# Expert tiles of a mixture-of-experts layer: first layer turned with streamed weights, second layer as three products of split operands, 71 tiles instead of 72

## The edit

- w2 of all experts is now resident from the stage before, and it is split: w2_high is the fp32r rounding (ScalarE, eight copies of 2048 columns inside the router's loop over windows), and w2_low the remainder (GpSimd, eight subtractions).
- w1 is no longer resident. SyncE loads the 1 MB of the tile's expert for each tile into one of two buffers, which lie in the space of the residual x (already stored by then). Load t waits until hidden_layer(t-2) is done.
- hidden_layer takes 128x128 blocks of w1 as weights and the turned rows as 128 moving columns (16 fp32 products), so that the hidden values come out turned already; turn_hidden and its VectorE copies are gone.
- ScalarE computes Silu twice per half, once rounded to fp32r (hid_high) and once in fp32; VectorE subtracts to hid_low. output_layer has 24 fp32r products with 256 moving columns: high by high, low by high, high by low.
- y has two PSUM buffers. The order on TensorE is now hidden_layer(t), turn_rows(t+1), output_layer(t-1). GpSimd's order stays; a gather now waits on the gate's pick (share_ready) instead of rT_ready.
- 71 tiles.

```diff
-TILES += TILES % 2
+PAIRS = TILES // 2
+HALF = HID // 2
...
             @block.gpsimd
             def _(pool):
+                for f in range(FC):
+                    pool.wait_ge(high_ready, f + 1)
+                    nc.gpsimd.tensor_tensor(w2_low[:, f, :].bitcast(F32R), w2_low[:, f, :], w2_high[:, f, :], ALU.subtract).then_inc(low_ready, 1)
...
                 for b in range(WINDOWS):
+                    if b % 4 == 0:
+                        nc.scalar.copy(w2_high[:, b // 4, :], w2_low[:, b // 4, :]).then_inc(high_ready, 1)
...
+                def load_w1(i, k):
+                    t = 2 * i + k
+                    e = sp.value_load(tile_off[0:1, bass.ds(t, 1)], min_val=0, max_val=EXPERTS - 1)
+                    wait(sp, h_full, 2 * t - 2)
+                    sp.dma_start(w1[:, k, :, :], w["w1"][:, :, bass.ds(e * HID, HID)]).then_inc(w1_loaded[k], 16)
...
                 def gather(t):
-                    if t >= 2:
-                        pool.wait_ge(rT_ready, t - 1)
+                    wait(pool, share_ready, t - 1)
...
                     for half in range(2):
-                        if k:
-                            pe.wait_ge(h_ready, 2 * t + half - 1)
-                        for c in range(DC):
-                            mm = nc.tensor.matmul(h_ps[half][:], rowsT[:, k % 2, c, :], w1[:, c, bass.ds(e * HID + half * 512, 512)], start=(c == 0), stop=(c == DC - 1))
+                        wait(pe, h_ready, 2 * t + half - 1)
+                        for f in range(4):
+                            for c in range(DC):
+                                at = half * HALF + f * P
+                                mm = nc.tensor.matmul(h_ps[half][:, f * P:(f + 1) * P], w1[:, k % 2, c, at:at + P], rowsT[:, k % 2, c, :],
+                                                      start=(c == 0), stop=(c == DC - 1))
...
                     for f in range(FC):
                         if f % 4 == 0:
-                            pe.wait_ge(hT_ready, 2 * t + f // 4 + 1)
-                        mm = nc.tensor.matmul(y_ps[:], hidT[:, f, :], w2[:, f, bass.ds(e * D, D)], start=(f == 0), stop=(f == FC - 1))
+                            pe.wait_ge(hid_ready, 2 * t + f // 4 + 1)
+                        at = bass.ds(e * D, D)
+                        for n, (h, v) in enumerate(((hid_high, w2_high[:, f, at]), (hid_low, w2_high[:, f, at]), (hid_high, w2_low[:, f, at].bitcast(F32R)))):
+                            mm = nc.tensor.matmul(y_ps[k % 2][:], h[:, k % 2, f, :], v, start=(f == 0 and n == 0), stop=(f == FC - 1 and n == 2))
                     mm.then_inc(y_full, 1)
...
-                def tile(i, k, first=False):
+                def tile(i, k, more):
                     hidden_layer(i, k)
-                    output_layer(i, k - 1, first)
-                    turn_rows(i, k + 1)
-                    turn_hidden(i, k)
+                    if more:
+                        turn_rows(i, k + 1)
+                    output_layer(i, k - 1)
...
                     for half in range(2):
                         act.wait_ge(h_full, 2 * t + half + 1)
+                        nc.scalar.activation(high, h_ps[half][:], ACT.Silu)
+                        wait(act, hid_ready, 2 * t + half - 1)
+                        nc.scalar.activation(hid[:, half, :], h_ps[half][:], ACT.Silu).then_inc(h_ready, 1)
...
+                def low_hidden(i, k):
+                    t = 2 * i + k
+                    for half in range(2):
+                        dve.wait_ge(h_ready, 2 * t + half + 1)
+                        nc.vector.tensor_tensor(low, hid[:, half, :], high, ALU.subtract).then_inc(hid_ready, 1)
```

More of the change, by code:

```diff
@@ L1080, with moe_blocks @@
 TILES = (WINDOWS * P * TOPK + EXPERTS * (P - 1)) // P
-TILES += TILES % 2
+PAIRS = TILES // 2
+HALF = HID // 2
 ROW = D + EXPERTS
 LIST_BUFS = 3
-def moe_blocks(nc, core, w, loads, w1_loads, out):
+def moe_blocks(nc, core, w, loads, w2_loads, out):
     local = ExitStack()
@@ L1102, in moe_blocks @@
         sums = out.rearrange("b p d -> (b p) d")
-        w1, w2 = w["w1"], sb("w2", [P, FC, EXPERTS * D])
-        w2_loads = Loads(core, "moe_w2")
-        w2_loads.add_parts(w2, w["w2"])
+        w2_low, w2_high = w["w2"], sb("w2_high", [P, FC, EXPERTS * D], F32R)
         take, put = sb("take", [P, TILES], U32), sb("put", [P, TILES], U32)
-        chosen = sb("chosen", [P, TILES, EXPERTS])
-        out_set = sem("out_set")
+        chosen_space = sb("chosen", [P, TILES + 1, EXPERTS])
+        chosen = chosen_space[:, 0:TILES, :]
+        out_set, high_ready, low_ready = sem("out_set"), sem("high_ready"), sem("low_ready")
         tile_off = sb("tile_off", [P, TILES], I32)
@@ L1123, in moe_blocks @@
             prob, t8 = (rsb(n, shape) for n in ("prob", "t8"))
-            spans = chosen[:].rearrange("p t e -> p (t e)")
+            spans = chosen_space[:].rearrange("p t e -> p (t e)")
             per = WINDOWS * EXPERTS
@@ L1157, in _ @@
                 sp.dma_start(out[WINDOWS], core.x[:, 0, :]).then_inc(out_set, 16)
-                w2_loads.start(sp)
                 sp.wait_ge(table_ready, 1)
@@ L1201, in _ @@
             def _(act):
+                w2_loads.wait(act)
                 for b in range(WINDOWS):
+                    if b % 4 == 0:
+                        nc.scalar.copy(w2_high[:, b // 4, :], w2_low[:, b // 4, :]).then_inc(high_ready, 1)
                     act.wait_ge(xT_full, b + 1)
@@ L1339, in _ @@
                 tiles8 = [P, TILES, EXPERTS]
-                v.tensor_tensor(over[:], a[:].unsqueeze(1).broadcast_to(tiles8), w["tile_no"][:, 0:TILES].unsqueeze(2).broadcast_to(tiles8), ALU.is_le).then_inc(step, 1)
+                v.tensor_tensor(over, a[:].unsqueeze(1).broadcast_to(tiles8), w["tile_no"][:, 0:TILES].unsqueeze(2).broadcast_to(tiles8), ALU.is_le).then_inc(step, 1)
                 dve.wait_ge(step, done + 1)
-                v.tensor_reduce(of_tile, over[:], AX.X, ALU.add).then_inc(step, 1)
+                v.tensor_reduce(of_tile, over, AX.X, ALU.add).then_inc(step, 1)
                 dve.wait_ge(step, done + 2)
@@ L1348, in _ @@
                 dve.wait_ge(step, done + 4)
-                v.tensor_tensor(chosen[:], of_tile.unsqueeze(2).broadcast_to(tiles8), w["falling"][:].unsqueeze(1).broadcast_to(tiles8), ALU.is_equal)
+                v.tensor_tensor(chosen, of_tile.unsqueeze(2).broadcast_to(tiles8), w["falling"][:].unsqueeze(1).broadcast_to(tiles8), ALU.is_equal)
                 dve.wait_ge(list_added, WINDOWS * TOPK)
@@ L1368, in moe_blocks @@
             rows, rowsT = tsb("rows", [P, 2, ROW]), tsb("rowsT", [P, 2, DC, P])
-            hid, hidT = tsb("hid", [P, HID]), tsb("hidT", [P, FC, P])
+            w1 = core.x[:].rearrange("p b d -> p (b d)")[:, 0:2 * DC * HID].rearrange("p (k c h) -> p k c h", k=2, c=DC)
+            hid = tsb("hid", [P, 2, HALF])
+            hid_high, hid_low = tsb("hid_high", [P, 2, FC, P], F32R), tsb("hid_low", [P, 2, FC, P], F32R)
             res = tsb("res", [P, 2, D])
             rT_ps = tpsum("rT", [P, DC, P])
-            h_ps = [tpsum(f"h{i}", [P, 512]) for i in range(2)]
-            hT_ps = [tpsum(f"hT{i}", [P, 4, P]) for i in range(2)]
-            y_ps = tpsum("y", [P, D])
+            h_ps = [tpsum(f"h{i}", [P, HALF]) for i in range(2)]
+            y_ps = [tpsum(f"y{i}", [P, D]) for i in range(2)]
             loaded = [sem(f"rows_loaded{i}") for i in range(2)]
+            w1_loaded = [sem(f"w1_loaded{i}") for i in range(2)]
             stored = [sem(f"rows_stored{i}") for i in range(2)]
@@ L1378, in moe_blocks, with wait, pairs, _ @@
             rT_full, rT_ready, h_full, h_ready = sem("rT_full"), sem("rT_ready"), sem("h_full"), sem("h_ready")
-            hT_full, hT_ready, y_full, y_ready = sem("hT_full"), sem("hT_ready"), sem("y_full"), sem("y_ready")
+            hid_ready, y_full, y_ready = sem("hid_ready"), sem("y_full"), sem("y_ready")
             block = tiles.enter_context(nc.Block())
-            PAIRS = TILES // 2
+            def wait(eng, of, count):
+                if not isinstance(count, int) or count > 0:
+                    eng.wait_ge(of, count)
+            def pairs(eng, body):
+                body(0, 1, True)
+                body(0, 2, True)
+                with eng.Fori(1, PAIRS - 1) as i:
+                    body(i, 1, True)
+                    body(i, 2, True)
+                body(PAIRS - 1, 1, True)
+                body(PAIRS - 1, 2, False)
+            @block.sync
+            def _(sp):
+                def load_w1(i, k):
[3 more added lines that the diff above has]
+                    sp.dma_start(w1[:, k, :, :], w["w1"][:, :, bass.ds(e * HID, HID)]).then_inc(w1_loaded[k], 16)
+                sp.wait_ge(out_set, 32)
+                load_w1(0, 0)
+                load_w1(0, 1)
+                with sp.Fori(1, PAIRS) as i:
+                    load_w1(i, 0)
+                    load_w1(i, 1)
+                load_w1(PAIRS, 0)
             @block.gpsimd
@@ L1400, in _ @@
```

(79 more changed lines are left out.)

## What the kernel has to compute

```python
# x: [32*128 tokens, 256]; w1: [8, 1024, 256]; w2: [8, 256, 1024]; TOPK = 2
probs = softmax(layernorm(x) @ router_w.T)
top_w, top_idx = top_k(probs, 2); top_w = softmax(top_w)
combine = sum(one_hot(top_idx, 8) * top_w[..., None], axis=1)
h = silu(einsum('td,efd->tef', xf, w1))
y = einsum('tef,edf->ted', h, w2) * expert_scale[None, :, None]
x = x + einsum('te,ted->td', combine, y)
```

## Where the time went without the edit

| | before |
|---|---|
| time, median of 3 runs | 3099.46 us (3098.52 to 3099.89) |
| profiled execution: its time, its span | 3094.36 us, 3092.5 us |
| mean granted TensorE clock | 0.955 |
| TensorE busy in the span | 2743.0 us (89%) |
| steady tiles, 2560 to 2800 us: TensorE busy | 229.79 of 240 us |
| same stretch: VectorE, ScalarE, GpSimd busy | 62.89, 33.38, 72.24 us |
| same stretch: granted clock, DMA busy share, rate | 1.00, 0.20, 31 GB/s |

### Its profile

One profiled execution on the slowest core, in us unless ns is written; L12 is line 12 of the kernel. 1 busy time (PEld: TensorE's weight loads), 2 busy tenths in 40 slices (PEclk: granted clock), 3 DMA queues, 4 the chain that ended last, 5 costly groups with the idle time before them and its releaser, 6 DMA issues. The chain is left out here.

```text
span 3092.5 us, 49836 instructions
## 1 busy us (share of the span) xinstructions
PE 2743.0 (89%) x15780; PEld 1875.2 (61%) x15781; DVE 1538.0 (50%) x3354; ACT 1168.5 (38%) x4438; POOL 904.5 (29%) x928
## 2 busy tenths in 40 slices
PE   6888879889889979999999997988888699999998
PEld 3555545545468767777776775444446566666665
DVE  5556566666653335444545445767774522222222
ACT  3344446565642224333443334656554011111111
POOL 2343333243322202221222112323321533333332
PEclk8989989999999989999999999999997599999999
DMA  4000000000000010000000003000005211111111
GB/s 161 0 0 0 0 21 11 20 10 10 10 1 0 0 31 1 0 0 0 0 0 0 0 0 129 21 15 8 8 8 162 65 32 31 31 31 31 31 31 26
DMA packets 60189, 72.43 MB, mean 23 GB/s; under 512 B 13408, under 2 KB 52192, under 8 KB 59616
## 3 DMA queue, kind: packets, MB, share of 16 engines
q0 software_dynamic: 16000, 27.57, 4.6%
q1 hardware_dynamic: 44128, 44.09, 4.4%
HBM read 53.55 MB, written 18.09 MB: 23 GB/s over the span
## 5 line engine op out<-in xcount | busy, mean ns | idle before, releaser
L648 ACT ACTIVATE l1a_probs<-l1a_score,l1a_negmax 128x144 f32<-128x144 f32 x512 | 187.1, 383 | 336.1 <-DVE l1a_negmax L783 336.1
L1428 PE MATMUL tile_h<-moe_w,tile_rowsT 128*128 x576 | 267.8, 608 | 26.3 <-DVE tile_rowsT L1498 26.0
L1482 ACT ACTIVATE tile_hid<-tile_h 128x512 f32<-128x512 f32 x144 | 86.0, 597 | 531.5 <-PE tile_h L1428 531.5
L1450 PE MATMUL tile_y<-moe_w,tile_hidT 128*128 x1152 | 260.5, 379 | 0.6 <-DVE tile_hidT L1506 0.6
L1513 DVE TENSOR_SCALAR tile_res<-tile_y,tile_share 128x256 f32<-128x256 f32 x72 | 34.8, 484 | 452.4 <-PE tile_y L1450 452.4
L1450 PEld LDWEIGHTS tile_y<-moe_w,tile_hidT 128*128 128x128 f32 x1152 | 219.1, 190 | 60.6 <-issue 34.8
L1400 POOL DMA_INDIRECT out<-tile_res,moe_put x72 | 114.3, 1588 | 418.4 <-DVE tile_res L1513 418.4
L400 POOL TENSOR_TENSOR l1x_probs<-l1x_probs,l1x_rinv 128x512 f32<-128x512 f32 x128 | 133.1, 1040 | 299.5 <-DVE l1x_rinv L797 299.5
L398 POOL TENSOR_TENSOR l1a_mem_probs<-l1a_probs,l1a_rinv 128x64 f32<-128x64 f32 x128 | 37.4, 292 | 612.5 <-DVE l1a_rinv L799 612.3
L648 ACT ACTIVATE l1x_probs<-l1x_score,l1x_negmax 128x128 f32<-128x128 f32 x512 | 180.5, 375 | 91.7 <-DVE l1x_negmax L783 91.7
L648 ACT ACTIVATE l0x_probs<-l0x_score,l0x_negmax 128x128 f32<-128x128 f32 x512 | 180.5, 375 | 90.2 <-DVE l0x_negmax L783 90.0
(11 more groups left out here) (302 smaller groups left out, 6779.8 us busy)
## 6 DMA issues: line engine op xcount, KB each, us to landing
moe_w<-in_moe_w POOLq DMA_DIRECT2D x8, 1024.0 KB, 14.6
moe_w<-in_moe_w SPq DMA_DIRECT2D x8, 1024.0 KB, 12.8
moe_table<-route_xn SPq DMA_DIRECT2D x1, 4224.0 KB, 14.2
l0x_ctx<-in_ctx SPq DMA_DIRECT2D x8, 512.0 KB, 3.7
l1x_ctx<-in_ctx SPq DMA_DIRECT2D x8, 512.0 KB, 3.7
out<-x_res SPq DMA_DIRECT2D x1, 4096.0 KB, 14.2
x_res<-in_x SPq DMA_DIRECT2D x1, 3584.0 KB, 16.3
l0x_mask_words<-in_key_mask SPq DMA_DIRECT2D x8, 256.0 KB, 3.8
```

The lines of the kernel that those rows point to most:

```text
L648: nc.scalar.activation(probs[:, s % held, n, :], score[s % ring][:, n, 0:keys], ACT.Exp, bias=negmax[:, s % held, n:n + 1], accum_out=rsum ...
L1428: mm = nc.tensor.matmul(h_ps[half][:], rowsT[:, k % 2, c, :], w1[:, c, bass.ds(e * HID + half * 512, 512)], start=(c == 0), stop=(c == DC ...
L1450: mm = nc.tensor.matmul(y_ps[:], hidT[:, f, :], w2[:, f, bass.ds(e * D, D)], start=(f == 0), stop=(f == FC - 1))
L1482: nc.scalar.activation(hid[:, half * 512:(half + 1) * 512], h_ps[half][:], ACT.Silu).then_inc(h_ready, 1)
```

## On the chip

The edit cost 5.7% of the run time.

| | before | changed |
|---|---|---|
| time, median | 3098.99 us (4 runs, 3097.49 to 3099.89) | 3274.55 us (4 runs, 3265.11 to 3286.29) |
| ratio | | 1.0569, 95% interval 1.0524 to 1.0614: slower |
| profiled execution: its time, its span | 3094.36 us, 3092.5 us | 3283.41 us, 3281.6 us |
| mean granted TensorE clock | 0.955 | 0.917 |
| first gather issued, first result of a tile on VectorE | 2457.3, 2476.1 us | 2472.7, 2492.8 us |

The first result comes 16.7 us later, the steps take 170.8 us more, the tail 1.6 us: together the 189.1 us of the two spans. A step took 8.55 us and now takes 11.1.

A forecast was written before the change was run, and what follows sets the result against it. The prediction took a scatter-gather loop through GpSimd as the bound: 68 steps of 8.9 us, some 23 us more, less about 12 for tiles, plus 4 to 8 for the router: about 17 more, 3117 us, range 3080 to 3165.

The forecast's parts named there:

- The main cause: Tile loop: turning next rows before the output layer makes gather t+3, behind scatter t, a loop through GpSimd, 8.8 us.
- The step that failed: Sum for one loop turn: 0.80, scatter 1.59, gap 0.30, landing 2.8, wake-up and turning 0.4, output layer 2.9: 8.8 us.
- scatter and gap: GpSimd in the loop: scatter 1.59 us, then a gap of 0.30 to the gather.
- gather to turning: Gather issue to turning of rows: landing 2.8 us plus part of 0.4 for wake-up and turning; tabled as 3.0.
- turning to the first output product: TensorE between turning rows and output layer: part of the 0.4 us for wake-up and turning; tabled as 0.2.
- first output product to the result: Output layer on TensorE: 24 split products starting 0.12 us apart, 2.9 us.
- the wait of almost 2 us: TensorE in every tile: only the hidden layer is left to do while the gather runs, so it waits.
- the weight stream: Per-tile weight load, starting as the gather is landing: may add 0.1 or 0.2 us; turn taken as 8.9.
- The router: Stage before the tiles: pays for rounding copies on ScalarE, partly in its idle time, 4 to 8 us more.
- ScalarE's rounding copies: Router: about 2 us each, from 1.48 us for 1536 columns elsewhere.
- The rival named in the prediction: Tile loop: gather lands before TensorE needs it, loop runs at 7.0 us, ending near 2990 us; chance of faster 0.21.
- TensorE's own work: Tile loop: TensorE alone would need about 7.0 us per tile, with the hidden layer at 3.8 and output layer 2.9.

## Review

### Why the prediction was wrong

The prediction was 3117 us with a range of 3080 to 3165; 3274.55 us were measured. The kernel is 5.7% slower because TensorE now turns the next rows ahead of the output layer, so that every tile has to go round through GpSimd's scatter and gather: TensorE waits for the gathered rows in every tile, 2.2 us on average, a tile takes 11.25 us where it took 8.55, and with these waits TensorE's granted clock falls to 0.85. The direction and the loop were forecast; what one turn of it costs was not, and the sum was too small by 158 us.

**The main cause, held.** The prediction said that turning the next rows ahead of the output layer closes a loop through GpSimd: output layer t, result, scatter t, gather t+3, turning of rows t+3, output layer t+1. The trace of the changed kernel shows exactly this chain, with TensorE idle for the gather in every tile. That this loop makes the kernel slow was shown by opening it in two ways. With each gather issued one tile earlier, ahead of the wait for the result, the kernel took 2965.7 us, 309 us less than the changed kernel and 4.2% less than the one before; with the output layer put back ahead of the turning, and VectorE's order to match, it took 3029.2 us.

**The step that failed.** The prediction's sum for one turn of the loop took the output layer at 2.9 us, the pace that 24 split products have while TensorE is kept busy, and the turning with its wake-up at 0.4 us, which the table splits evenly between two rows. Beside the terms of that sum stand the means over steady tiles of the changed kernel, and of the same kernel with 16 useless products in the wait for the gather, in us:

| piece of a turn | predicted | changed kernel | with the wait filled |
|---|---|---|---|
| end of the output layer, or start of the result, to start of the scatter | 0.80 | 0.77 | 0.76 |
| scatter and gap | 1.89 | 1.89 | 1.89 |
| gather to turning | 3.0 | 3.07 | 2.95 |
| turning to the first output product | 0.2 | 1.01 | 1.01 |
| first output product to the result | 2.9 | 4.51 | 3.30 |
| period | 8.8, taken as 8.9 | 11.25 | 9.91 |

The largest miss is the last piece, 1.6 us, and 1.2 of them are TensorE's clock. In the loop it idles 2.2 us per tile for the gather and 0.5 us once more, and the granted clock of the tiles is 0.85 where it was 1.00; 60% of the output layer's steps run at 1.2 GHz, 0.21 us apart instead of 0.12. The cost was shown by filling the wait with useless products: clock 1.00, this piece 3.30 us, and the kernel at 3197.8 us, 77 us faster. The prediction saw the wait of almost 2 us and gave it no price beyond its own length. The Trainium skill ("TensorE: Matmul & The Clock Gate", section "HAM oscillation — how this bites in real kernels") describes the pattern in another kernel: DMA waits of about 3 to 5 us, one in every round of its loop, send the engine back to the low clock each time. The trace agrees on the pattern, 0.85 with the wait in every tile and 1.00 with it filled; but the waits were shorter here, 2.2 and 0.5 us, and were enough.

The other 0.4 us of this piece are no matter of the clock, as they are there at 1.00 too: 24 steps of 0.12 us leave out that the second product starts 0.22 us after the first, and that 0.41 us pass from the start of the last product to the start of the result.

**The second miss** is the 0.8 us between turning and output layer. TensorE reads the tile's expert number into a register there. In the kernel before it had the same read, but no wait for a DMA stood before it, and the products in flight covered it: its output layer was not idle for it. Behind the wait for the gather nothing covers it. With the read moved ahead of the wait the kernel took 3225.8 us, 49 us less than the changed kernel, with this piece at 0.26 us.

Both misses, less the small differences of the other pieces, make a turn 2.35 us longer than the 8.9 taken; times 68, the number of turns, they are 160 us. The profiled execution of the changed kernel took 189 us more than that of the kernel before, where the prediction had 17 us more. Of the 172 us between, 160 are these, and some 11 lie ahead of the first result, which came 16.7 us later where 4 to 8 had been put down. (In that sum, 68 turns of 8.9 us were called 23 us more than as many old ones; with the 8.51 us that the prediction read for the old tile it would be 26, and 23.6 with the mean of 8.55. This changes little.)

**Terms that were about right, or small.** Scatter, gap and landing (median 2.9 us) came as read from the trace before; the weight stream added next to nothing to the landing in the steady tiles. The last four gathers took longer, 3.9 to 5.3 us from issue to turning, and the last three turns of the loop 12.8 to 13.8 us; why was not pursued. The router was put at 4 to 8 us more; from its start to the first gather it took 109.8 us (2362.9 to 2472.7) instead of 99.6, so 10.2 more. ScalarE's rounding copies took 1.9 us each, as the prediction had them, but something else stretched as well: VectorE's normalisation of the windows, one instruction per window, grew from 10.4 to 44.8 us beside GpSimd's eight subtractions:

```profile
L1226 DVE TENSOR_SCALAR route_xn<-x_res,mean,rstd 128x256 f32<-128x256 f32 x32 | 44.8, 1477 | 0.3 <-PEq L110 0.3
...
L1166 POOL TENSOR_TENSOR moe_w<-moe_w,moe_w_high 128x2048 fp32r<-128x2048 f32 x8 | 36.9, 4619 | 18.1 <-ACT moe_w_high L1207 17.8
```

(groups by line of the changed kernel, 2340 to 2480 us: busy us, mean ns of one, idle before.) Eight of VectorE's 32 took 4.6 to 4.8 us, one beside each of the eight subtractions of 4.6 us, where the median is 0.40. The last of them ends at 2407.68, and TensorE's last turning of a window follows at 2408.01, so at its end this part of the router waits for VectorE and not for the copies. The Trainium skill ("SBUF — State Buffer", section "Who interferes with whom") says that the two engines share a pair of ports: where VectorE's instruction uses both pairs, as its tensor_scalar can, the one that is issued first holds the shared pair for its whole length while the other stands still. These durations agree, but no run here took the subtractions or the copies away, so how the 10.2 us divide between them is not shown. The router also starts 5.2 us later than before; 3.9 us of that arise between 1900.6 and 1949.1 us, around the start of the cross attention beside which the resident weights load. The cause of this was not pursued.

**The rival named in the prediction**, that the gather lands in time and the loop runs at TensorE's 7.0 us, ending near 2990 us, is not what this kernel does, as TensorE waits for the gather in every tile; but it is what it does once each gather is issued one tile earlier: 6.66 us per tile, 2965.7 us. So the estimate of TensorE's own work was 0.34 us too high. The hidden layer with turned operands takes 3.57 us for 32 half-products, 0.11 us each, where 0.12 had been assumed.

### What to carry to other kernels

When an operation moves on one engine, follow each of its inputs back through the queues of the others. An in-order queue (here gather t+3 behind scatter t) is harmless as long as enough work stands between its two ends, and becomes the loop that sets the period when the order on another engine takes this work out. A gather issued one place earlier was worth 309 us here.

Once TensorE has a wait of some 2 us in every tile, price it at more than its length: what follows it can run at half clock, and register reads that were hidden behind running products come out into the open. Here these two, 1.2 and 0.8 us per tile, cost more than the longer loop that the prediction had summed, 8.9 us where a tile had taken 8.55.

### What the runs showed of the hardware

- Waits of 2.2 and 0.5 us (means) in a period of 11.25 us went with a granted clock of 0.85, and a wait of 2.15 us alone, in 10.4 us, with 0.87. With the long wait filled the clock was 1.00, with 0.25 and 0.57 us idle in 9.91 us, and a single wait of 0.60 us in 7.53 us left it at 1.00 too.
- A register read of one number on TensorE cost 0.75 us per tile where it followed a wait for a DMA (1.01 us from turning to output layer, 0.26 with the read moved ahead), and nothing visible where products were in flight.
- fp32 products with 128 moving columns and new 128x128 weights for each half-product started 0.11 us apart (32 in 3.57 us), so the finer cut cost TensorE nothing against the 512 moving columns of the kernel before, where the layer took 3.70 us.
- A stream of 1 MB of weights per tile, with 198 GB/s of DMA in all and a DMA share of 0.71, left the landing of a gather at a median of 2.8 us.
